# Two plain fp32 qkv units at the start, weights in long runs, and the gate parts of the modulation one unit later

**Profiler page.** How to read it: one execution, slowest core, us unless ns; L and a number is a source line. 1 busy time by engine, 2 the same in 40 slices (tenths; PEclk the granted TensorE clock), 3 DMA queues, 4 the chain that set the end, 5 groups by cost and what they waited for, 6 DMA issues and landing times.

```text
span 1709.8 us, 35576 instructions
## 1 busy us (share of the span) xinstructions
PE 1681.2 (98%) x11672; PEld 1535.4 (90%) x11672; DVE 1140.3 (67%) x2724; ACT 956.3 (56%) x2165; POOL 504.2 (29%) x740
## 2 busy tenths in 40 slices
PE   6999999999999999999999999999999999999998
PEld 3799999999999999989998888888888999999998
DVE  5788888888888888888733433432346766676676
ACT  5777777777777777777854444444434333333332
POOL 1355555555555555555002111111000000000000
PEclk9999999999999999999999999999999999999999
DMA  9501111111111111112646676666356666666665
GB/s 275 146 29 55 36 47 55 55 55 39 44 55 55 55 37 46 63 57 79 218 164 230 231 241 236 240 232 229 136 190 213 207 218 208 204 215 212 203 214 180
DMA packets 111443, 244.04 MB, mean 143 GB/s; under 512 B 12160, under 2 KB 27276, under 8 KB 111376
## 3 DMA queue, kind: packets, MB, share of 16 engines
q1 hardware_dynamic: 111376, 243.17, 44.0%
HBM read 157.97 MB, written 85.16 MB: 142 GB/s over the span
## 4 chain that ended last, share of the span: by engine, by line
PE 94%; ACT 1%; DMA 1%; DVE 1%; issue 1%; SPq 1%; ACTq 0%; DVEq 0%
PE acc L1598 26%; PE acc L1811 23%; PE q_ps L673 20%; PE y_ps L736 7%; PE pt_ps L703 3%; PE ts_ps L693 3%; PE ts_ps L685 2%; PE tk_ps L685 2%; PE o_ps L709 2%; PE y_ps L653 1%; DMA ada<-ada_b_dram 1%; PE y_ps L610 1%; PE o_ps L711 1%; PE y_ps L723 1%; PE acc L1749 1%
## 5 line engine op out<-in xcount | busy, mean ns | idle before, releaser
L1334 POOL TENSOR_TENSOR rpow<-ssg,minus_half 128x8 f32<-128x8 f32 x128 | 222.4, 1738 | 316.2 <-DVE ssg L1228 316.2
L1811 PE MATMUL acc<-w_hi,a_hi 128*128 128x288 f32 x987 | 294.1, 298 | 3.1 <-DVE a_lo L1949 3.1
L1811 PE MATMUL acc<-w_lo,a_hi 128*128 128x288 f32 x987 | 291.0, 295 | 0.0
L1811 PE MATMUL acc<-w_hi,a_lo 128*128 128x288 f32 x987 | 290.7, 295 | 0.0
L1865 ACT ACTIVATE a_hi<-a_lo_raw 128x896 fp32r<-128x896 f32 x144 | 137.1, 952 | 217.2 <-PE acc L1811 216.5
L1620 ACT ACTIVATE g<-acc,fc_b 128x512 f32<-128x512 f32 (+1 forms) x162 | 102.0, 639 | 232.2 <-PE acc L1598 231.2
L921 ACT ACTIVATE pr<-ts_ps,neg_max 128x128 f32<-128x128 f32 x512 | 145.6, 368 | 96.1 <-DVE neg_max L1181 95.9
L1811 PEld LDWEIGHTS acc<-w_hi,a_hi 128*128 128x128 f32 x987 | 186.1, 189 | 6.6 <-issue 3.5
L1811 PEld LDWEIGHTS acc<-w_lo,a_hi 128*128 128x128 f32 x987 | 186.5, 189 | 0.0
L1811 PEld LDWEIGHTS acc<-w_hi,a_lo 128*128 128x128 f32 x987 | 186.4, 189 | 0.0
L1630 DVE TENSOR_TENSOR g<-g 128x256 f32<-128x256 f32 (+1 forms) x81 | 32.0, 395 | 222.5 <-ACT g L1620 222.5
(11 more groups left out here) (206 smaller groups left out, 3840.6 us busy)
## 6 DMA issues: line engine op xcount, KB each, us to landing
a_lo_raw<-gelu_sums SPq DMA_DIRECT2D x144, 384.0 KB, 3.3
gelu_sums<-g SPq DMA_DIRECT2D x63, 768.0 KB, 4.0
xin<-x_dram SPq DMA_DIRECT2D x32, 288.0 KB, 2.9
xres<-x_dram SPq DMA_DIRECT2D x32, 288.0 KB, 3.2
gate<-gate_msa_rows SPq DMA_DIRECT2D x32, 288.0 KB, 4.0
x_after_attention<-x SPq DMA_DIRECT2D x32, 288.0 KB, 2.1
row<-x_after_attention SPq DMA_DIRECT2D x32, 288.0 KB, 4.3
bias<-gated_fc_bias_rows SPq DMA_DIRECT2D x32, 288.0 KB, 4.6
```

Source lines behind the costliest of these rows:

```text
L1334: nc.gpsimd.tensor_tensor(rpow[:, :], ssg[:, :], minus_half[:, :], ALU.pow).then_inc(qk_pow, 1)
L1811: ins = nc.tensor.matmul(acc[:, bank, 0:NH], a[:, s, :], w[:, s, :], start=(k == 0 and j == 0), stop=(k == MP - 1 and j == 2))
```

**Timings so far.**

| what | value |
|---|---|
| time, median of 3 runs | 1711.7 us (1711.19 to 1713.94) |
| the profiled execution's own time | 1711.62 us |
| its span | 1709.8 us |
| PE busy over the span | 1681.2 us (98%) |
| DVE, ACT busy | 1140.3 us (67%), 956.3 us (56%) |
| 0 to 10 us: PE busy, DMA | 3.02 us, 210 GB/s |
| 10 to 20 us | 8.80 us, 254 GB/s |
| 20 to 30 us | 4.41 us, 322 GB/s, granted clock 0.67 |
| 30 to 40 us | 9.19 us, 308 GB/s |
| 40 to 50 us | 9.60 us, 304 GB/s |
| 50 to 60, 60 to 70 us | 10.00 us, 10.00 us |
| 70 to 80 us | 8.68 us |

**Computes.**

```python
mod = silu(c) @ ada_w.T + ada_b          # c: 32 x 576, six parts of 576
shift_msa, scale_msa, gate_msa, shift_mlp, scale_mlp, gate_mlp = split(mod, 6)
gate_msa = tanh(gate_msa); gate_mlp = tanh(gate_mlp)
h = rmsnorm(x, g1) * (1 + scale_msa) + shift_msa      # x: 32 x 128 x 576
q, k, v = (h @ qkv_w.T + qkv_b)                        # 16 heads of 36
q = rmsnorm(q, qg) * 36 ** -0.5; k = rmsnorm(k, kg)
o = softmax(q @ k.T) @ v
x = x + gate_msa * (o @ proj_w.T + proj_b)
h2 = rmsnorm(x, g2) * (1 + scale_mlp) + shift_mlp
out = x + gate_mlp * (gelu(h2 @ fc1_w.T + fc1_b) @ fc2_w.T + fc2_b)
```

**Change tried.** The host lays out the weights so that every partition's part of one load is one run in memory: one for the main blocks of a qkv, proj or modulation load, one for its tail; the four gains come in one load and the modulation's bias row with its tail. Units 0 and 1 of batch 0 are computed by qkv_whole: five plain fp32 matmuls on the raw weights, with no split. Their split, which batch 1 needs, is made in slots 0 and 1. w_hi and w_lo are each cut into a main part and tails, with semaphores of their own, so that the matmuls of a unit can start on the high part alone; the split of the bias rows, which was an operation over all columns, becomes part of each unit's tails. The split of units 2 and 3 on ScalarE stands behind the copies of the transposed q and k of slots 1 and 2. ada_part 2 moves from slot 0 to slot 1 and ada_part 3 from slot 1 to slot 2, and the loads 6 and 7 go ahead of those of unit 3's weights. 14 matmuls on zeros are put ahead of the first product, and 4 after the first transposes of x.

```diff
+IDLE = (14, 4)
+WHOLE = 2
...
-        wq_hi = sb("wq_hi", [P, KF, 3 * D], F32R)
-        wq_raw, wq_lo = landing(nc, sb, "wq_lo", [P, KF, 3 * D])
+        wq_hi = sb("wq_hi", [P, G, KF, GC], F32R)
+        wq_raw, wq_lo = landing(nc, sb, "wq_lo", [P, G, KF, GC])
...
             def load_w(n):
-                src, c0, cols, (raw, x_raw, y_raw), _ = steps[n]
+                (main, tail), c0, cols, (raw, x_raw, y_raw), _ = steps[n]
                 c = slice(c0, c0 + cols)
-                sp.dma_start(raw[:, :, c], src[0:KF * P, c].rearrange("(k p) n -> p k n", p=P)
-                             ).then_inc(w_in[n], 16)
+                sp.dma_start(raw.rearrange("p k n -> p (k n)"), main).then_inc(w_in[n], 16)
                 for dst in (x_raw[0:TAIL, c], x_raw[TAIL:P, c], y_raw[0:TAIL, c]):
-                    sp.dma_start(dst, src[KF * P:D, c]).then_inc(w_in[n], 16)
+                    sp.dma_start(dst, tail).then_inc(w_in[n], 16)
...
-                    c0 = PARTS[i] * D + (j % 2) * NH
-                    cols, landed = slice(c0, c0 + NH), ada_in[j % ADA_BUFS]
+                    q, landed = 2 * PARTS[i] + j % 2, ada_in[j % ADA_BUFS]
                     dst = ada[:, j % ADA_BUFS, :, :]
-                    sp.dma_start(dst[:, 0:KF, :], ada_wt[0:KF * P, cols].rearrange("(k p) n -> p k n", p=P)
-                                 ).then_inc(landed, 16)
-                    sp.dma_start(dst[0:TAIL, KF, :], ada_wt[KF * P:D, cols]).then_inc(landed, 16)
-                    sp.dma_start(dst[TAIL:TAIL + 1, KF, :], ada_b[:, cols]).then_inc(landed, 16)
-
-            sp.dma_start(condt[:, 0:KF, :], cond_t[0:KF * P, :].rearrange("(k p) n -> p k n", p=P)
-                         ).then_inc(cond_in, 16)
-            sp.dma_start(condt[0:TAIL, KF, :], cond_t[KF * P:D, :]).then_inc(cond_in, 16)
-            load_ada(0, 1)
+                    sp.dma_start(dst[:, 0:KF, :].rearrange("p k n -> p (k n)"), ada_wt[q]).then_inc(landed, 16)
+                    sp.dma_start(dst[0:TAIL + 1, KF, :], ada_b[q]).then_inc(landed, 16)
+
+            sp.dma_start(condt[:, 0:KF, :].rearrange("p k b -> p (k b)"), cond_w).then_inc(cond_in, 16)
+            sp.dma_start(condt[0:TAIL, KF, :], cond_tail).then_inc(cond_in, 16)
+            load_ada(0, 1, 2)
             sp.dma_start(xin[:, :], x[0]).then_inc(x_in, 16)
-            load_ada(2)
-            for i, g in enumerate((g1, g2, qg, kg)):
-                sp.dma_start(gains[:, i:i + 1], g.partition_broadcast(P)).then_inc(gains_in, 16)
-            sp.dma_start(fc2_b_rows, fc2_b.partition_broadcast(B)).then_inc(fc2_b_in, 16)
+            sp.dma_start(gains[:, :], gain_rows).then_inc(gains_in, 16)
             sp.wait_ge(bias_zeroed, 2)
             load_bias(0)
             load_ada(3)
             load_w(0)
+            sp.dma_start(fc2_b_rows, fc2_b.partition_broadcast(B)).then_inc(fc2_b_in, 16)
             sp.wait_ge(x_scaled, 1)
             sp.dma_start(xin[:, :], x[1]).then_inc(x_in, 16)
             load_w(1)
             load_ada(4, 5)
             load_w(2)
+            load_ada(6, 7)
             load_w(3)
-            load_ada(6, 7)
             load_w(4)
...
+            def keep_busy(count):
+
+
+                for _ in range(count):
+                    nc.tensor.matmul(o_ps[:, :], qs[:, 0:T], qs[:, :], start=True, stop=True)
+
+            pe.wait_ge(idle_ready, 1)
+            keep_busy(IDLE[0])
...
+            keep_busy(IDLE[1])
             pe.wait_ge(ident_r_made, 1)
             pe.wait_ge(constants, 1)
-            pe.wait_ge(bias_split, 1)
...
-            def qkv(g, parity, first, last_):
+            def qkv(g, parity, first, last_, early):
                 for n in range(first, last_):
                     hi, w, k = passes[n]
+                    if early == 0 and n == 0:
+                        pe.wait_ge(w_main_hi, g + 1)
+                    if early == 0 and n == KF:
+                        pe.wait_ge(w_main_split, g + 1)
+                    if early == 0 and n == 2 * KF:
+                        pe.wait_ge(w_split, g + 1)
                     a = h_hi[:, parity, :] if hi else h_lo
-                    mov = w[:, g * GC:(g + 1) * GC] if k == KF else w[:, k, g * GC:(g + 1) * GC]
+                    mov = w[:, g * GC:(g + 1) * GC] if k == KF else w[:, g, k, :]
...
+            def qkv_whole(g):
+
+                cols = slice(g * GC, (g + 1) * GC)
+                pe.wait_ge(w_in[g], 64)
+                for k in range(KF):
+                    nc.tensor.matmul(q_ps[:, g % 2, 0:GC], h[:, k * P:(k + 1) * P], wq_raw[:, g, k, :],
+                                     start=(k == 0), stop=False)
+                nc.tensor.matmul(q_ps[:, g % 2, 0:GC], o[0:TAIL + 1, 0:T], wq_y_raw[0:TAIL + 1, cols],
+                                 start=False, stop=True).then_inc(qkv_done, 1)
...
+                whole = early == 0 and g < WHOLE
+                if whole:
+                    qkv_whole(g)
+                elif run:
+                    if g == (WHOLE if early == 0 else 0):
                         pe.wait_ge(h_hi_made, b + 1)
                     if early > 0 or g >= 2:
                         pe.wait_ge(qk_scaled, u - 1)
                         pe.wait_ge(v_left, u - 1)
-                    qkv(g, parity, 0, BEFORE_SCORES[g])
+                    qkv(g, parity, 0, BEFORE_SCORES[g], early)
...
                 if early == 0:
-                    if g == 0:
+                    if g == 1:
                         ada_part(2, y_ps)
-                    if g == 1:
+                    if g == 2:
                         pe.wait_ge(tanh_done, 1)
                         ada_part(3, y_ps)
...
-                    if early == 0:
-                        pe.wait_ge(w_split, g + 1)
                     slot(b, g, early, parity)
 
             pe.wait_ge(coef_made, 2)
+            pe.wait_ge(h_made, KT)
...
             def w_hi(n):
-
-                _, c0, cols, (raw, x_raw, y_raw), (hi, _, x_, y_) = steps[n]
+                w_hi_main(n)
+                w_hi_tails(n)
+
+            def w_hi_main(n):
+
+                _, c0, cols, (raw, _, _), (hi, _, _, _) = steps[n]
                 act.wait_ge(w_in[n], 64)
-                if n == 0:
-                    act.wait_ge(bias_split, 1)
-                elif n >= 2:
+                c = slice(c0, c0 + cols)
+                nc.scalar.activation(hi, raw, ACT.Copy).then_inc(w_main_hi, 1)
+
+            def w_hi_tails(n):
+
+                _, c0, cols, (_, x_raw, y_raw), (_, _, x_, y_) = steps[n]
+                if n in (0, G):
+                    act.wait_ge(bias_in[n // G], 32)
+                if n >= 2:
                     act.wait_ge(w_split, n - 1)
                 c = slice(c0, c0 + cols)
-                nc.scalar.activation(hi[:, :, c], raw[:, :, c], ACT.Copy)
-                nc.scalar.activation(aside[64:128, (n % 2) * GC:(n % 2) * GC + cols], x_raw[64:128, c], ACT.Copy)
+                nc.scalar.activation(aside_x(n)[64:128, :], x_raw[64:128, c], ACT.Copy)
+                nc.scalar.activation(aside_b(n)[96:128, :], y_raw[96:128, c], ACT.Copy)
                 nc.scalar.activation(x_[0:64, c], x_raw[0:64, c], ACT.Copy)
-                nc.scalar.activation(y_[0:64, c], y_raw[0:64, c], ACT.Copy).then_inc(w_hi_done, 1)
+                nc.scalar.activation(y_[0:96, c], y_raw[0:96, c], ACT.Copy).then_inc(w_hi_done, 1)
...
-                if early == 0 and g != 2:
-                    w_hi((2, 3, None, 4)[g])
+                if early == 0 and g == 2:
+                    tanh_of(3, 1)
+                elif early == 0:
+                    w_hi((0, 1, None, 4)[g])
                 if early == 1 and g == 0:
                     w_hi(5)
-                    bias_hi(1)
...
+                if early == 0 and g in (1, 2):
+                    w_hi(g + 1)
...
             def w_lo(n):
-
-                _, c0, cols, (raw, x_raw, _), (hi, lo, x_, _) = steps[n]
+                w_lo_main(n)
+                w_lo_tails(n)
+
+            def w_lo_main(n):
+
+                _, c0, cols, (raw, _, _), (hi, lo, _, _) = steps[n]
+                dve.wait_ge(w_main_hi, n + 1)
+                if n < WHOLE:
+                    dve.wait_ge(qkv_done, n + 1)
+                c = slice(c0, c0 + cols)
+                nc.vector.tensor_tensor(lo, raw, hi.bitcast(F32), ALU.subtract).then_inc(w_main_split, 1)
+
+            def w_lo_tails(n):
+
+                _, c0, cols, (_, x_raw, y_raw), (_, _, x_, y_) = steps[n]
                 dve.wait_ge(w_hi_done, n + 1)
                 c = slice(c0, c0 + cols)
-                nc.vector.tensor_tensor(lo[:, :, c], raw[:, :, c], hi[:, :, c].bitcast(F32), ALU.subtract)
-                nc.vector.tensor_tensor(x_[64:128, c], x_raw[64:128, c],
-                                        aside[64:128, (n % 2) * GC:(n % 2) * GC + cols].bitcast(F32), ALU.subtract
+                nc.vector.tensor_tensor(x_[64:128, c], x_raw[64:128, c], aside_x(n)[64:128, :].bitcast(F32), ALU.subtract)
```

(133 more changed lines are left out.)

**Outcome.** Change in run time: +0.36%.

The changed kernel takes 1720.49 us (median of 6 runs, 1718.29 to 1722.49) against 1712.12 us (1711.19 to 1715.38) before: ratio 1.0036, 95% interval 1.0024 to 1.0049, that is 6.2 us slower by the ratio. The medians themselves are 8.4 us apart; against the median of 25 later runs of the kernel before, 1714.2 us, the difference is 6.3 us. The profiled execution took 1720.6 us, 9.0 us above the profiled one of before, which is among the fast ones of its kernel.

The account below looks back on a forecast made before the run. TensorE, gapless past 80 us, was taken as the bound, so only start-up counted: about 6 us won become 1.1 us lost at the fourth unit, a later stall shrinks 0.7 to 1.3; sum about zero, 1711.5 us, range 1707 to 1715.

Parts of the forecast that it names:

- the change acts only through the shift of the start-up: Whole kernel: TensorE is busy without a gap past 80 us, so only the start-up shift counts; sum about zero.
- unit 0 starts near 20.4 us, 6 us earlier: Start-up, first qkv unit: with raw weights it needs only the modulated h, so it starts near 20.4 us, not 26.75.
- the two units in plain fp32 end near 28.0 us: First batch, units 0 and 1: a plain fp32 unit takes 3.8 us, so both end near 28.0 us.
- unit 2 and unit 3 wait for their split behind the copies, some 3 us each: First batch: ScalarE splits behind the stack copies; stacks near 34, unit 2 near 37; stacks 48.1, unit 3's high part 50.8.
- these units then take 4.5 and 4.6 us: First batch, paced by the split: unit 2 from near 37 to 41.5 us; unit 3, high part at 50.8, ends near 55.4.
- The sum of it: End of unit 3, first batch: near 55.4 us; about 6 us won at the first unit become 1.1 us lost.
- the later stall behind the projection's split shrinks by 0.7 to 1.3 us: Near 76 us, behind the projection's split and its bias: the 1.32 us stall shrinks by 0.7 to 1.3 us.
- The other side: Start-up: early chain finishes several microseconds sooner, or shorter split waits, giving 1707 us; faster by over 0.2% had chance 0.27.

**Why the prediction missed.**

The forecast was 1711.5 us, no change; the kernel became 6.2 us slower by the ratio (1720.49 us).

**The main cause.** The attention stage computes its first batch in four units, 0 to 3, each in a slot of its own. The changed kernel no longer splits the weights of units 0 and 1 ahead of their products, but ScalarE then makes these splits (3.8 us each) in the first two slots, copies the transposed q and k after them, and makes the split of unit 2, later of unit 3, last. TensorE waits 3.30 us ahead of unit 2 and 2.80 us ahead of unit 3 for it, and after these waits it runs at the lower of its two clock levels for a while (granted clock 0.50, that is 1.2 GHz, from 42 to 46 us and from 58 to 60 us). With the same splits moved ahead of the copies, and everything else of the change kept, the kernel took 1714.16 us, 0.07% under the kernel before on the same chip (ratio 0.9993, interval 0.9981 to 1.0006, against 1.0036): the order of ScalarE's work is the whole loss, as far as the interval can tell. With only the two waits filled with matmuls it lost 0.12% instead of 0.36%, that is 4.1 of the 6.2 us; in the profiled executions some 3 us of the gain can be followed to the filled waits. So some 3 to 4 us came through the clock and the rest through the waits themselves.

**That the change acts only through the shift of the start-up: right.** In the five kernels profiled beside the kernel before, the shift at the end of unit 3 of the first batch and the shift of the whole time agree within 0.7 us (+8.7 and +9.0 us for the change).

**That unit 0 starts near 20.4 us, 6 us earlier: nearly right.** It started at 21.44 us, 5.31 us earlier. The chain ahead of it did come sooner, as forecast: the transposes of x started at 19.16 us instead of 20.72.

**That the two units in plain fp32 end near 28.0 us: 3.4 us off.** Modulation part 2, which follows them, started at 31.44 us. The start was 1.0 us late; unit 0 ran at a clock of 0.83 in that stretch (its first eight matmul records took 4.30 us, against 3.14 us where the clock was 1.00), which is 1.2 us; and unit 1 waited 1.15 us for its weights, a wait that the sum did not have. At full clock the price was good: 3.87 us for a plain unit against 3.8.

**That unit 2 and unit 3 wait for their split behind the copies, some 3 us each: right.** They waited 3.30 and 2.80 us. For unit 2, ScalarE was on unit 1's split until 37.9 us, with the transposes done at 37.2 us. For unit 3, ScalarE stood idle for 4.61 us just ahead, but had the tanh and the copies before the split in its program.

**That these units then take 4.5 and 4.6 us: this is the step that failed.** The sum paced them by the operations of the split and had no term for slower matmuls behind a wait. Unit 2 took 6.65 us instead of 4.5 (6.24 without its short wait, against 3.48 before) and unit 3 5.3 instead of 4.6. With the two waits filled with matmuls and the clock at 1.00 they took 4.65 and 4.81 us: at full clock the forecast prices held. The kernel before had shown it already: its first unit took 4.5 us after a wait of 5.27 us, its second 3.0. The Trainium skill (TensorE: Matmul & The Clock Gate, Part 1: The HAM clock gate) puts it so: "the default state is throttled, and activity releases the throttle". By that rule a wait costs twice, and the traces agree: the filled waits held the clock at 1.00, and units 2 and 3 and the modulation part between them took 2.7 us less.

**A wait left out.** The next x is transposed only after ScalarE's second tanh, now right behind the modulation part that feeds it: a wait of 0.82 us in the changed kernel, for which no term stood.

**The sum of it.** Unit 3 ended at 63.1 us, not at 55.4, 7.7 us late. The start of unit 0 is 1.0 us of this, the wait for unit 1's weights 1.15, the wait for the tanh 0.8. Slower matmuls are the largest term, some 4.3 us: 1.2 in unit 0, 2.1 in unit 2, 0.3 in modulation part 3 and 0.7 in unit 3. Together 7.3 of the 7.7 us are told.

**That the later stall behind the projection's split shrinks by 0.7 to 1.3 us: half of it at best.** It went from 1.32 to 0.96 us.

**The other side was looked for in the wrong place.** The strongest alternative named was a faster kernel, by longer runs and earlier loads that end the first chain sooner, or by shorter waits for the splits. The longer runs brought nothing: with them alone the kernel took 1713.11 us, ratio 0.9993 (0.9981 to 1.0004), and its transposes of x started at 20.72 us as before. The whole change did bring the transposes 1.6 us forward and unit 0 5.3 us, and even with the splits ahead of the copies, where no wait for ScalarE's split is left, nothing of it reached the end.

**What to carry to other kernels.**

Work that is taken off the path to the first product is not gone; ask which engine does it now, in which slot, and what stands ahead of it and behind it in that engine's program order. Here the same operations cost 6.2 us behind two small copies and nothing ahead of them, although the engine stood idle for 4.61 us while one of them was due. Price each wait of TensorE with the slower matmuls that follow it, by a stretch of the kernel's own trace that shows such a wait. And when modulation products are used to fill holes, check that their loads have landed at the new time: put back at their old places here, they made the kernel 7.5 us slower still.

**What the runs showed of the hardware that was not expected.**

Longer runs did not make the loads faster. From 0 to 60 us the kernel before, with runs of 1,152 and 1,728 bytes, moved its data in more than twice as many packets as the same kernel with the weights in long runs, at the same mean rate. The heads of the DMA view of the two kernels, in this order:

```profile
DMA packets 13274, 15.15 MB, mean 252 GB/s; under 512 B 2031, under 2 KB 12882, under 8 KB 13270
```

```profile
DMA packets 5666, 15.11 MB, mean 252 GB/s; under 512 B 1043, under 2 KB 3038, under 8 KB 5662
```

Both had to move the same weights in that time, so the three stretches of ten microseconds from 20 us on, in which the DMA engines were busy all through, say more: 322, 308 and 304 GB/s before, 309, 296 and 307 GB/s with the long runs. The Trainium skill (DMA: Bandwidth & Descriptors, Specifications) asks for 512 bytes or more for the line rate. By that rule nothing was to be won above it, and the trace agrees: no stretch of the three is clearly faster with the long runs.

The lower clock did not come at a fixed place. The same unit 0 in plain fp32, after the same fillers (14 matmuls ahead of the first product and 4 just ahead of the unit), took 4.30 us for its first eight matmul records in the changed kernel, 3.79 and 3.59 us in two others and 3.14 us in a fourth, with the program up to there unchanged on TensorE. So these fillers did not secure full clock: it was there for all of the unit in one of the four profiled executions. Executions of one kernel scatter too, and with their clock: of 25 runs of the kernel before, the three slowest took 1719.74 to 1720.34 us at a mean granted clock of 0.993 and 0.994, the others 1711.29 to 1717.24 us at 0.995 to 0.998.
